# Moving the sums of every fourth cross unit from ScalarE to VectorE

## The edit

The cross units of the last of the four tiles (n % 4 == 3, eight to a chunk) are summed by VectorE: one `tensor_reduce` of 128x1024 into the sixteen columns that ScalarE's sixteen activations filled. It stands in the order where the first half of ScalarE's sums stood. ScalarE sums the units of the other three tiles as before. A semaphore of its own counts VectorE's sums; the reuse of the buffers and the turn of the sums wait for the one or the other.

```diff
+VECTOR_TILE = TILES - 1
+
+def scalar_sums(v):
+    return v - v // TILES
 ...
             def turn_cross(c):
-                pe.wait_ge(cross_summed, 2 * CROSS * (c + 1))
+                pe.wait_ge(cross_summed, 2 * scalar_sums(CROSS * (c + 1)))
+                pe.wait_ge(cross_reduced, CROSS // TILES * (c + 1))
 ...
                 dve.wait_ge(cross_ready, v + 1)
-                if v >= CSLOTS:
-                    dve.wait_ge(cross_summed, 2 * (v - CSLOTS + 1))
+                if v >= CSLOTS and (v - CSLOTS) % TILES == VECTOR_TILE:
+                    dve.wait_ge(cross_reduced, (v - CSLOTS) // TILES + 1)
+                elif v >= CSLOTS:
+                    dve.wait_ge(cross_summed, 2 * scalar_sums(v - CSLOTS + 1))
 ...
+            def reduce_cross(v):
+                c, n = divmod(v, CROSS)
+                m, t = n // TILES, n % TILES
+                dve.wait_ge(cross_product_ready, v + 1)
+                if n == VECTOR_TILE and c > 0:
+                    dve.wait_ge(aux_filled, AUX[("cross turn", c - 1)] + 1)
+                at = 2 * m * OCTET
+                dve.tensor_reduce(cross_sb[:, t, at:at + 2 * OCTET],
+                                  cross_product[:, v % CSLOTS, :, :].rearrange("p s (f d) -> p s f d", d=D),
+                                  AXIS.X, ALU.add).then_inc(cross_reduced, 1)
 ...
+                elif event[0] == "cross sum" and event[1] % TILES == VECTOR_TILE and event[2] == 0:
+                    reduce_cross(event[1])
 ...
-                elif event[0] == "cross sum":
+                elif event[0] == "cross sum" and event[1] % TILES != VECTOR_TILE:
                     sum_cross(event[1], event[2])
```

More of the change, by code:

```diff
@@ L243, in program @@
         cross_summed = sem("cross_summed")
+        cross_reduced = sem("cross_reduced")
         sums_done = sem("sums_done")
```

## What the kernel has to compute

```
e = stack([tbl_f[ids[:, f]] for f in range(32)], axis=1)      # (2048, 32, 64)
z = sum(e, axis=-1)
outer = einsum('bpd,pde,bpe->bp', e[:, II], kernels, e[:, JJ])  # 496 pairs, i < j
h = concatenate([z, outer, dense_ctx], axis=1)                # (2048, 544)
h = maximum(h @ W_top1 + b_top1, 0)
h = maximum(h @ W_top2 + b_top2, 0)
y = h @ W_top3
```

## Where the time went without the edit

| | before |
|---|---|
| median of 3 runs | 882.38 us |
| the profiled execution, its own time | 883.89 us |
| span of its profile | 881.9 us |
| TensorE busy | 822.4 us (93%) |
| VectorE busy | 630.6 us (72%) |
| ScalarE busy | 556.4 us (63%) |
| chain that ended last, by engine | PE 73%, ACT 15%, POOL 6% |
| ScalarE's cross sums (L563) in that chain | 13% |
| mean granted TensorE clock | 0.986 |

### Profiler output for the unedited kernel

How to read it: one execution, slowest core, us unless ns; L and a number is a source line. 1 busy time by engine, 2 the same in 40 slices (tenths; PEclk the granted TensorE clock), 3 DMA queues, 4 the chain that set the end, 5 groups by cost and what they waited for, 6 DMA issues and landing times.

```text
span 881.9 us, 14588 instructions
## 1 busy us (share of the span) xinstructions
PE 822.4 (93%) x4160; PEld 294.0 (33%) x4160; DVE 630.6 (72%) x612; ACT 556.4 (63%) x4209; POOL 484.0 (55%) x518
## 2 busy tenths in 40 slices
PE   0268999999999999999999999999999999999977
PEld 0122333333333333333333333333333333333322
DVE  0136889998864579889864579889984469889820
ACT  0000089999910579898921389898931279989941
POOL 6777777777776307777757316777757325500000
PEclk9968999999999999999999999999999999999999
DMA  2134325111111001111101000111101000000000
GB/s 79 51 121 123 82 68 138 28 28 28 29 27 26 12 1 28 28 27 28 27 20 26 10 7 22 29 28 26 29 19 25 12 11 18 20 1 1 1 1 0
DMA packets 22528, 28.37 MB, mean 32 GB/s; under 512 B 10784, under 2 KB 11568, under 8 KB 22448
## 3 DMA queue, kind: packets, MB, share of 16 engines
q0 software_dynamic: 16384, 16.81, 8.4%
q1 hardware_dynamic: 6032, 10.62, 3.9%
q10 hardware_dynamic: 32, 0.01, 0.0%
HBM read 27.40 MB, written 0.01 MB: 31 GB/s over the span
## 4 chain that ended last, share of the span: by engine, by line
PE 73%; ACT 15%; POOL 6%; issue 4%; DVE 2%; DMA 0%; DVEq 0%; POOLq 0%
PE ps_t L387 31%; PE ps_z L416 17%; ACT cross_product L563 13%; PE ps_t L403 10%; PE ps_x L429 8%; POOL octet L319 3%; PE ps_x L438 3%; PE ps_x L347 3%; POOL x_rows L319 2%; DVE product L499 1%; ACT x_sb L544 1%; DVE product L503 1%; ACT h_sb L568 0%; PE ps_x L362 0%; DMA x_rows<-tbl,ids_sb 0%
## 5 line engine op out<-in xcount | busy, mean ns | idle before, releaser
L503 DVE TENSOR_TENSOR product<-ps_t,x_sb 128x1024 f32<-128x1024 f32 x352 | 417.4, 1217 | 132.6 <-PE ps_t L387 132.6
L563 ACT ACTIVATE cross_product<-cross_product 128x64 f32<-128x64 f32 x2048 | 490.0, 244 | 9.1 <-DVE cross_product L515 5.2
L319 POOL DMA_INDIRECT x_rows<-tbl,ids_sb x384 | 362.3, 944 | 238.1 <-DVE extra_sb L485 121.2
L387 PE MATMUL ps_t<-x_sb,k_sb 64*128 64x512 f32 x1536 | 394.0, 622 | 0.7
L563 ACT ACTIVATION_READ_ACCUMULATOR cross_product<-cross_product 128x1 f32 x2048 | 389.0, 190 | 0.0
L387 PEld LDWEIGHTS ps_t<-x_sb,k_sb 64*128 64x128 f32 x1536 | 135.3, 188 | 200.5 <-issue 92.4
L416 PE MATMUL ps_z<-product,selector 128*32 128x512 f32 x1536 | 186.3, 603 | 1.9 <-DVE product L499 1.9
L515 DVE TENSOR_TENSOR cross_product<-ps_t,octet 128x1024 f32<-128x1024 f32 x128 | 155.8, 1217 | 30.6 <-PE ps_t L403 30.6
L319 POOL DMA_INDIRECT octet<-tbl,ids_sb x128 | 121.0, 945 | 42.0 <-issue 38.6
L403 PE MATMUL ps_t<-kc_sb,x_sb 64*128 64x512 f32 x512 | 137.4, 613 | 0.0
L544 ACT COPY x_sb<-ps_x 128x512 f32<-128x512 f32 x64 | 37.3, 582 | 134.6 <-PE ps_x L347 134.6
(11 more groups left out here) (24 smaller groups left out, 83.1 us busy)
## 6 DMA issues: line engine op xcount, KB each, us to landing
k_sb<-kg SPq DMA_DIRECT2D x12, 512.0 KB, 3.8
x_rows<-tbl,ids_sb POOLq DMA_INDIRECT x384, 2.4
octet<-tbl,ids_sb POOLq DMA_INDIRECT x128, 2.4
kc_sb<-kc SPq DMA_DIRECT2D x4, 512.0 KB, 5.1
w_sb<-w SPq DMA_DIRECT2D x1, 1280.0 KB
w_sb<-w SPq DMA_DIRECT2D x1, 512.0 KB
y<-y_sb ACTq DMA_DIRECT2D x16, 0.5 KB
ids_sb<-ids SPq DMA_DIRECT2D x1, 192.0 KB, 4.8
```

The lines of the kernel that those rows point to most:

```text
L319: nc.gpsimd.indirect_dma_start(rows[:, t, at:at + D], None, tables[f], bass.IndirectOffsetOnAxis(ap=ids_sb[:, c, n:n + 1], axis=0),).then_ ...
L387: ins = pe.matmul(ps_t[:, bank + side, :], k_sb[rows, u, :], x_sb[rows, (c * ROWS + left // 2) % XSLOTS, :], start=True, stop=True)
L503: ins = dve.tensor_tensor(product[:, v % PSLOTS, :, :], ps_t[:, bank:bank + 2, :], x_sb[:, at:at + 1, :].to_broadcast([P, 2, CHUNK]), ALU. ...
L563: ins = act.activation(terms, terms, ACT.Copy, accum_out=cross_sb[:, t, at:at + 1])
```

## Forecast, written ahead of the run

VectorE was taken as a limit beside ScalarE, with 0.75 us per burst free. Reductions using the gap 9.9, those behind it 6.8, tower -1.1: 15.6 us, cut to 14, giving 896.4 us, range 889 to 901.5.

## Measured

Slower: a run takes 2.1% more time than it did.

| | before | after |
|---|---|---|
| median of 4 runs | 882.38 us | 901.23 us (901.11 to 901.60) |
| ratio | | 1.0212 (95%: 1.0197 to 1.0228) |
| the profiled execution, its own time | 883.89 us | 901.28 us |
| span of its profile | 881.9 us | 899.3 us |
| VectorE busy | 630.6 us | 665.3 us |

What follows compares the result with a forecast made beforehand.

Steps and rivals of the forecast that it cites:

- VectorE is a limit beside ScalarE in the first chunk: Stretches with cross units, 120 to 241 us: VectorE nearly full too, 29.07 of 32.00 us, with 0.75 us per burst free.
- had ScalarE alone set the pace: Rival, first chunk: gaps take reductions whole, 15 bursts fall from 8.12 to 7.6 us, about 875 us; faster: chance 0.09.
- The size of one reduction: Each 128x1024 reduction on VectorE: 1.13 us of pitch, estimated from 676 ns at half length and a 1217 ns product.
- The gap takes what falls into it: VectorE's gap per burst: a reduction that can use it costs 1.13 - 0.75 = 0.38 us, together 9.9 us.
- 26 of the 32 fall where they can use the gap: VectorE's order, three users behind each cross unit: 26 reductions use the gap at 0.38 us each, 9.9 us.
- six behind it: Three reductions in the first chunk, one in each other, miss the gap and cost 1.13 us each, together 6.8.
- three of the 26 run beside the tower: Beside the tower VectorE has room, so three of the reductions that use the gap save 1.1 us.
- ScalarE's relief: 32 of 128 cross sums leave ScalarE, 31 us in the first chunk; VectorE's pace there gives back next to none.
- The small discount for delay absorbed at row and chunk boundaries: At row and chunk boundaries some delay may be absorbed, so 15.6 us is cut to 14.

## Looking back

### Why the prediction was right in its direction and short in its size

The main cause: VectorE, not ScalarE, bounds the stretches with cross units. Its only free time there is one gap of 0.75 us per burst, in which TensorE sums four plain units and then makes the next unit, and 14 of the 32 reductions do not fall where they can use such a gap. They cost 1.13 us each, which is their whole pitch (the distance from start to start of instructions that follow each other directly). That is 15.8 us of the 19.4 us that the traces show from the first reduction on. With the reductions added to the kernel before and nothing taken off ScalarE, it took 902.1 us, as long as the changed one (901.2); with the same reductions moved to the place of the next burst, 889.7.

- That VectorE is a limit beside ScalarE in the first chunk, although the chain names ScalarE there and it is busy 32.00 us of 32.00: held. With a quarter of ScalarE's sums left out and nothing put on VectorE the kernel took 880.8 us, a gain of 1.6 us; had ScalarE alone set the pace, about 7 us were forecast. In the first chunk a period with a burst and a turned row (one row transposed by TensorE and copied by ScalarE) takes ScalarE 8.12 us (32 sums and a copy) and VectorE 8.22 (six products of 1.13, a sum of 0.6, and the 0.85 that the gap is worth). A like period of the second chunk, where ScalarE has time to spare, takes VectorE 8.22 us too. The gaps that bound one such period in each chunk, in the kernel before (start, length, what, idle before):

```profile
208.43 1.23 DVE L503 TENSOR_TENSOR product<-ps_t,x_sb 128x1024 f32<-128x1024 f32 x1 [0.75 <-PE ps_t L387]
216.65 1.23 DVE L503 TENSOR_TENSOR product<-ps_t,x_sb 128x1024 f32<-128x1024 f32 x1 [0.75 <-PE ps_t L387]
...
345.76 1.23 DVE L503 TENSOR_TENSOR product<-ps_t,x_sb 128x1024 f32<-128x1024 f32 x1 [0.74 <-PE ps_t L387]
353.98 1.23 DVE L503 TENSOR_TENSOR product<-ps_t,x_sb 128x1024 f32<-128x1024 f32 x1 [0.75 <-PE ps_t L387]
```

  The 7.6 us of the second chunk, to which the periods were to fall if ScalarE alone set the pace, are therefore no measure: it has bursts with fewer units and no turned row among them, 6.50 us each, and its average says nothing of a period like this one. The Trainium skill, "Perfetto Trace Analysis", section Identifying the Most-Contended Engine, says that the engine with the highest occupancy is the most contended and the one to optimize first (TensorE it judges by other measures). By that rule this stretch points to ScalarE, with 32.00 us of 32.00 against VectorE's 29.07. The 8.22 and 8.12 us and the gain of only 1.6 us show that here VectorE, with its gap counted in, set the pace, and ScalarE stood right behind it.
- The size of one reduction, estimated at 1.13 us of pitch from a sum of half the length: held (1209 ns long, 1.13 us of pitch). The Trainium skill, "VectorE: DVE Perf Modes", section The TRN2 errata, gives (N+151)/0.96 ns for an fp32 tensor_tensor that adds N elements. An estimate by that formula for 1024 elements is 1224 ns; the trace has 1217 for the product and 1209 for the reduction, which are other operations.
- The gap takes what falls into it: held, a little better than said. Such a reduction costs 0.28 us in most cases, not 0.38, since the gap gives back 0.85 us and not 0.75.
- The step that failed is the count: "26 of the 32 fall where they can use the gap", six behind it. It was 14 that cost their whole pitch, 14 that found all or part of a gap and 4 at the ends of chunks. A reduction comes three users (units, plain or cross) behind its cross unit. Those that stood one or two users ahead of a gap could use it; those that stood four or five ahead could not, but for one. I took a cross unit early in a group of four plain units to be near enough to that group's burst. But in nine cases a second cross unit comes in between, and the reduction stands four users ahead of the next gap and two behind the last. The six that were forecast to stand too far off did so, and one of them cost 0.76 us only. This makes six of 1.13 into fourteen, 9 us more, and takes 4.7 us off the 9.9 of the partly hidden ones (5.2 measured).
- That three of the 26 run beside the tower (the three layers of the chunk before, on TensorE), where VectorE has room, which was to save 1.1 us: wrong. They are among the nine. Each cost 1.12 to 1.13 us, since it stood behind the last long gap of the tower (4.4 us) and too far ahead of the next one. With the reductions held to the next burst, where a gap of 1.19 us lies, the same three cost nothing.
- ScalarE's relief, put at "next to none": 1.6 us by itself. On top of the reductions it is worth less still, at most 0.9 us (901.2 against 902.1 us with ScalarE fully loaded), and the traces of these two kernels show the same 19.4 us.
- The small discount for delay absorbed at row and chunk boundaries (15.6 cut to 14) had the size of what the end of the first chunk gave back, 1.6 us. Besides, the four reductions at chunk ends cost nothing.

Together 14 us were forecast and 18.85 measured, which is 901.2 us, inside the range of 889 to 901.5 us but 0.3 us from its upper end. In the terms of the sum, 15.6 us become 19.4: 9.0 more for the whole pitches and 1.1 for the tower, less 4.7 for the partly filled gaps and the chunk ends and 1.6 at the end of the first chunk. So part of the miscount was made good by other terms, and that the time fell inside the range owes something to luck. That the loss comes of VectorE's time at these places, and not of the new waits between engines, is shown by the kernel before with 32 reductions of idle weights added at the places of the change: it has no such waits and took 902.1 us. What was not tried is a fourth PSUM slot for TensorE's results. It would show whether the gap itself comes of TensorE's being three slots ahead of VectorE at most, as I read it.

### What to carry to other kernels

VectorE was 91% busy here with its idle time in one regular gap, and it had no room except in that gap. In such a case ask of each added instruction whether it stands ahead of the gap within what the buffers let the other engine run ahead, and count that through the actual order, not by a rule of thumb. The same work cost 18.85 us where its data happened to be ready and 7.2 us when held back to the gap, and at half the length, shorter than the gap, next to nothing. An engine that is busy without a break and named by the chain of waits can still not be the one that sets the pace; taking work off it alone tells what it is worth, here 1.6 us.

### What the runs showed beside this

The profiled executions differ ahead of the first reduction, where the programs are the same. The windows from 44 to 90 us (busy by engine, then the granted clock), the kernel before and then the changed one:

```profile
44.00:90.00 46.00, 36.43 (x160) 12.98 (x160) 24.00 (x25) 2.34 (x4) 34.73 (x38) 0.74 0.39 118
```

```profile
44.00:90.00 46.00, 35.97 (x180) 13.36 (x184) 26.99 (x28) 2.92 (x5) 34.72 (x38) 0.86 0.42 127
```

The granted clock's mean, 0.74 against 0.86 of the full 2.4 GHz, goes with more matmuls done in the same window, and the changed kernel comes out of this stretch ahead. The kernel before took 883.89 us in that execution and 882.38 in the median, so a difference of two spans can carry 1.5 us that has nothing to do with the change.
